# Expert lists whose row buffers come free after the transposes, and a reordered cross attention batch

## The edit

**Experts.** POOL copies the token numbers and weights of each list out of `rows_in` into two tables that hold all 16 lists, `slot_ids` and `slot_weights` (`keep_meta`). The scatters and `weigh_output` read the tables. A load of list `l` now waits for the transposes and the two copies of list `l - 3` and no longer for its scatters. `load_output(0)` moves from list 11 to list 13 and waits for the scatters of the first 8 lists. ACT issues one Silu on a column that nobody reads, ahead of the stage.

**Cross attention.** The input's norm (batch `b + 2`) moves to the front: DVE's statistics to the start of unit 0, POOL's `xn2` from unit 2 to unit 0 (ahead of the experts' norm), PE's transpose and the two halves from unit 3 to unit 2. `xT2_hi` and `xT2_lo` get two buffers. DVE packs the keys ahead of the second maximum, PE's context keys and ACT's copy of them move from unit 2 to unit 3, the output transpose and the logits go behind the fourth unit's scores on PE and behind `padded` on DVE.

```diff
@@ block.sync: loads
             for l in range(LISTS):
                 if l >= 3:
-                    wait_sent(2 * (l - 3) + 1)
-                if l == NE + 3:
+                    sp.wait_ge(xg_in_bank, 2 * (l - 3) + 2)
+                    sp.wait_ge(meta_taken, 2 * (l - 3) + 2)
+                if l == NE + 5:
+                    wait_sent(2 * NE - 1)
                     load_output(0)
@@ block.gpsimd: scatters
+            def keep_meta(l):
+                k = l // NE
+                pool.wait_ge(rows_loaded[l % 3], 16 * (l // 3 + 1))
+                nc.gpsimd.tensor_copy(slot_ids[:, l, :], rows_in[:, l % 3, :, ROW - 1 - k].bitcast(I32)).then_inc(meta_taken, 1)
+                nc.gpsimd.tensor_copy(slot_weights[:, l, :], rows_in[:, l % 3, :, k * (ROW - 1)]).then_inc(meta_taken, 1)
+            for l in range(3):
+                keep_meta(l)
             for n in range(UNITS_OF_ROWS):
                 l, c, e, k, first, tiles = unit_of(n)
+                pool.wait_ge(meta_taken, 2 * l + 2)
                 pool.wait_ge(y_ready, n + 1)
                 for j in range(tiles):
-                    row = rows_in[:, l % 3, first + j, :].bitcast(I32)
...
+                if c == 0 and l + 3 < LISTS:
+                    keep_meta(l + 3)
@@ block.vector: weigh_output
+                dve.wait_ge(meta_taken, 2 * l + 2)
+                weight = slot_weights[:, l, first:first + tiles]
@@ block.scalar: cross attention, and ahead of the experts
-                    if g == 2 and valid(1):
+                    if g == 3 and valid(1):
                         n = b + 1
                         act.wait_ge(ca_keys_in_bank, n + 1)
...
+                    if g == 2 and valid(2):
+                        act.wait_ge(ca_xT_in_bank, b + 3)
+                        if valid(-3):
+                            act.wait_ge(ff_xT_taken, b - 2)
+                        nc.scalar.activation(xT2_hi[:, parity, :], ps[7][:, 0:P], ACT.Copy, scale=X2_SCALE).then_inc(ca_xT_high, 1)
...
+            nc.scalar.activation(idle[:, :], neg_half[:, :], ACT.Silu)
@@ block.vector: cross attention, behind the unit's maximum
+                    if g == 2 and valid(2):
+                        dve.wait_ge(ca_xT_high, b + 3)
+                        nc.vector.scalar_tensor_tensor(out=xT2_lo[:, parity, :], in0=ps[7][:, 0:P], scalar=X2_SCALE,
...
@@ block.tensor: cross attention
+                    if g == 2 and valid(2):
+                        pe.wait_ge(ca_norm, b + 3)
+                        if not valid(0):
+                            pe.wait_ge(sa_residual, NB + b - 1)
+                        nc.tensor.transpose(ps[7][:, 0:P], xn2[:, :], ident[:, :]).then_inc(ca_xT_in_bank, 1)
...
                     if g == 3:
                         if valid(-3):
                             pe.wait_ge(ff_xT_taken, b - 2)
+                        if valid(2):
+                            pe.wait_ge(ca_xT_taken, b + 3)
...
-                        if g > 0:
-                            apply_values(b - 1, g - 1)
+                    if valid(-1) and g > 0:
+                        apply_values(b - 1, g - 1)
```

More of the change, by code:

```diff
@@ L261, in build @@
         xg = sb("xg", [P, 2, 2, CAPACITY], F16)
+        slot_ids = sb("slot_ids", [P, LISTS, LT], I32)
+        slot_weights = sb("slot_weights", [P, LISTS, LT])
+        idle = sb("idle", [P, 1])
         rows_in = w1[:, :, :, :, :].rearrange("p a i h e -> p (a i h e)").bitcast(F32)[:, 0:3 * LT * ROW].rearrange(
@@ L694, in cross_attention @@
                             "p (h e) -> p h e", e=E2), ACT.Copy, scale=1.0 / QKV_SCALE).then_inc(ca_v_taken, 1)
[L695 to L698, removed]
-                        if valid(-2):
-                            act.wait_ge(ca_zT_in_bank, b - 1)
-                        nc.scalar.activation(xT2_hi[:, :], ps[7][:, 0:P], ACT.Copy, scale=X2_SCALE).then_inc(ca_xT_high, 1)
+                    if g == 3 and valid(1):
+                        n = b + 1
+                        act.wait_ge(ca_keys_in_bank, n + 1)
+                        nc.scalar.copy(kT2[:, n % 3, :, 0:P], ps[5][:, :].rearrange(
+                            "p (t k) -> p t k", t=4)).then_inc(ca_keys_taken, 1)
                     if valid(-1):
@@ L1395, in cross_attention @@
                         last.then_inc(ca_zq_in_bank, 1)
-                    if g == 2 and valid(1):
+                    if g == 2 and valid(-3):
+                        pe.wait_ge(ff_norm, b - 2)
+                        pe.wait_ge(ca_residual, b - 2)
+                        nc.tensor.transpose(ps[7][:, 2 * P:3 * P], xn3[:, :], ident[:, :]).then_inc(ff_xT_in_bank, 1)
+                    if g == 2 and valid(2):
[3 more added lines that the diff above has]
+                        nc.tensor.transpose(ps[7][:, 0:P], xn2[:, :], ident[:, :]).then_inc(ca_xT_in_bank, 1)
+                    if g == 3 and valid(1):
+                        if valid(-2):
+                            pe.wait_ge(ca_normalised, b - 1)
+                        else:
+                            pe.wait_ge(ca_q_packed, n + 1)
+                        for k, (xs, w) in enumerate(((xT2_hi, w2_hi), (xT2_hi, w2_lo), (xT2_lo, w2_hi))):
+                            last = mm(ps[near][:, 0:P], xs[:, n % 2, :], w[:, 2, :], k == 0, k == 2)
+                        last.then_inc(ca_v_in_bank, 1)
+                    if g == 3 and valid(1):
                         pe.wait_ge(ca_context_keys, n + 1)
@@ L1402, in cross_attention @@
                         last.then_inc(ca_keys_in_bank, 1)
-                    if g == 2 and valid(-3):
-                        pe.wait_ge(ff_norm, b - 2)
-                        pe.wait_ge(ca_residual, b - 2)
-                        nc.tensor.transpose(ps[7][:, 2 * P:3 * P], xn3[:, :], ident[:, :]).then_inc(ff_xT_in_bank, 1)
-                    if g == 3 and valid(1):
-                        if valid(-2):
-                            pe.wait_ge(ca_normalised, b - 1)
-                        else:
-                            pe.wait_ge(ca_q_packed, n + 1)
-                        for k, (xs, w) in enumerate(((xT2_hi, w2_hi), (xT2_hi, w2_lo), (xT2_lo, w2_hi))):
-                            last = mm(ps[near][:, 0:P], xs[:, :], w[:, 2, :], k == 0, k == 2)
-                        last.then_inc(ca_v_in_bank, 1)
+                    if valid(0):
+                        scores(b, g)
+                    if g == 0 and valid(-2):
+                        apply_values(b - 2, UNITS - 1)
+                    if valid(-1):
+                        transposed_scores(b - 1, g)
                     if g == 3:
```

109 lines of the change are left out of this document (44 added, 65 removed).

## The computation

```python
x = x + attn(layernorm(x))            # causal, 16 heads of 64, own ln_w/ln_b, biases
x = x + xattn(layernorm(x), ctx)      # 16 heads of 8; keys and values: 128 of ctx and 128 of x
x = x + ffn(layernorm(x))             # 8 experts, top 2, capacity 640 slots per choice and expert

# xattn, for each sequence
q, k, v = split(x @ w_qkv.T)
k, v = concat([extra_k, k]), concat([extra_v, v])
out = softmax(q * 8 ** -0.5 @ k.T) @ v
return out @ w_proj.T + b_proj

# ffn, all 4096 tokens together
probs = softmax(x @ gate_w.T); top_p, top_i = top_k(probs, 2)
w = top_p / (sum(top_p) + 1e-9)
keep = rank_of_token_in_its_expert < 640      # a rank for each of the two choices
out[token] += w * (silu(x @ gate_e.T) * (x @ up_e.T)) @ down_e.T   # for kept pairs
```

## The kernel as it stood

| | us |
|---|---|
| Median of 3 runs | 1139.51 (1137.63 to 1140.44) |
| The profiled execution | 1138.84 |
| Its span, first to last instruction | 1137.1 |
| PE busy | 903.4 (79%) |
| DVE busy | 761.8 (67%) |
| ACT busy | 604.8 (53%) |
| POOL busy | 519.5 (46%) |

### Profiler output for the unedited kernel

How to read it: one execution, slowest core, us unless ns; L and a number is a source line. 1 busy time by engine, 2 the same in 40 slices (tenths; PEclk the granted TensorE clock), 3 DMA queues, 4 the chain that set the end, 5 groups by cost and what they waited for, 6 DMA issues and landing times.

```text
span 1137.1 us, 29575 instructions
## 1 busy us (share of the span) xinstructions
PE 903.4 (79%) x11543; PEld 710.5 (62%) x11543; DVE 761.8 (67%) x1899; ACT 604.8 (53%) x1390; POOL 519.5 (46%) x877
## 2 busy tenths in 40 slices
PE   5899999999999996988888888888884555552570
PEld 4688888888888785666666666666663444442450
DVE  4888878888788875677877877877766433332352
ACT  2666666666666664666656666666552432221230
POOL 4444444444445453245357465475556223332333
PEclk9999999999999999899999999999986767676775
DMA  9940000000000000000001000010400111113115
GB/s 205 173 132 2 2 2 2 2 2 2 2 2 2 2 1 11 11 16 11 12 20 35 11 28 23 18 33 17 127 21 31 46 39 41 44 39 104 40 45 166
DMA packets 54494, 43.28 MB, mean 38 GB/s; under 512 B 10004, under 2 KB 48203, under 8 KB 54357
## 3 DMA queue, kind: packets, MB, share of 16 engines
q1 hardware_dynamic: 49408, 32.94, 12.1%
q0 software_dynamic: 4608, 8.30, 2.3%
q10 hardware_dynamic: 340, 0.14, 0.1%
HBM read 21.46 MB, written 21.12 MB: 37 GB/s over the span
## 4 chain that ended last, share of the span: by engine, by line
DVE 44%; PE 27%; issue 13%; DMA 8%; POOL 4%; ACT 2%; SPq 1%; POOLq 0%; DVEq 0%; ACTq 0%
PE ps L1150 23%; DVE nmax L1012 9%; DVE nmax L775 6%; DVE rsum L782 5%; DMA w<-slots 4%; POOL y_part L602 4%; DVE zT L808 3%; DVE kT L825 3%; DMA y_part<-wo_all,w 3%; DVE raw_gu L820 2%; DVE kT L912 2%; DVE q_part L912 1%; DVE rinv L785 1%; PE ps L1473 1%; DVE xT L792 1%
## 5 line engine op out<-in xcount | busy, mean ns | idle before, releaser
L1012 DVE TENSOR_REDUCE nmax<-ps 128x2 f32<-128x512 f32 x256 | 163.8, 682 | 36.6 <-PE ps L1150 35.7
L708 ACT ACTIVATE probsT<-ps 128x512 f32<-128x512 f32 x256 | 139.5, 601 | 57.5 <-PE ps L1150 55.3
L602 POOL DMA_INDIRECT y_part<-wo_all,w x80 | 79.7, 996 | 157.2 <-DVE wo_all L1102 128.5
L635 ACT ACTIVATE probs<-ps,nmax 128x128 f32<-128x128 f32 x512 | 143.3, 383 | 10.7 <-DVE nmax L775 10.7
L1150 PE MATMUL ps<-probsT,va 128*32 128x128 f32 x2048 | 139.1, 278 | 5.2 <-ACT zT L713 5.2
L480 POOL TENSOR_TENSOR probs<-probs,rinv 128x512 f32<-128x512 f32 x128 | 133.1, 1040 | 17.8 <-DVE rinv L785 17.8
L629 ACT COPY probsT<-ps 128x512 f32<-128x512 f32 x128 | 75.2, 588 | 100.0 <-PE ps L1201 99.9
L1150 PEld LDWEIGHTS ps<-probsT,va 128*32 128x32 f32 x2048 | 104.8, 111 | 23.4 <-issue 16.2
L775 DVE TENSOR_REDUCE nmax<-ps 128x4 f32<-128x512 f32 x128 | 83.4, 673 | 38.8 <-PE ps L1150 38.8
L1150 PE MATMUL ps<-xT_hi,w 128*128 128x128 f16 x1024 | 98.7, 222 | 7.0 <-DVE raw_gu L820 5.0
L1473 PE MATMUL ps<-ident_h,w 128*128 128x128 f16 x160 | 19.4, 273 | 103.7 <-DMA w<-slots 102.7
(11 more groups left out here) (219 smaller groups left out, 2338.4 us busy)
## 6 DMA issues: line engine op xcount, KB each, us to landing
slots<-blank SPq DMA_DIRECT2D x1, 5200.0 KB, 43.2
w<-slots SPq DMA_DIRECT2D x16, 325.0 KB, 2.8
y_part<-blank SPq DMA_DIRECT2D x2, 2048.0 KB, 31.2
ctx_row<-in_ctx SPq DMA_DIRECT2D x32, 128.0 KB, 2.0
raw_gu<-y_part SPq DMA_DIRECT2D x16, 256.0 KB, 4.6
out_x<-x_all SPq DMA_DIRECT2D x8, 256.0 KB, 4.4
y_part<-wo_all,w POOLq DMA_INDIRECT x80, 2.2
slots<-rows,slot POOLq DMA_INDIRECT x64
```

Source lines behind the costliest of these rows:

```text
L602: nc.gpsimd.indirect_dma_start(y_part[k], bass.IndirectOffsetOnAxis(ap=row[:, ROW - 1 - k:ROW - k], axis=0), y_sb[:, n % YB, j, :], None, ...
L635: last = nc.scalar.activation(probs[:, u, i * P:(i + 1) * P], ps[u][:, i * P:(i + 1) * P], ACT.Exp, bias=nmax[:, u, i:i + 1])
L708: last = nc.scalar.activation(probsT[:, 2 * (t % 2) + a, :], ps[2 + a][:, :], ACT.Exp)
L1012: last = nc.vector.reduce_max(nmax2[:, b % 2, t:t + 2, l + a], ps[a][:, :].rearrange("p (t k) -> p t k", t=2), AX_X, negate=True)
```

## Expected

Expert loads waiting for scatters, one round of 14.5 us per list, were taken as the bound, beside cross attention's steps. Saving 106.2 and 12 us from 1137.1 gave a span of 1018.9, forecast 1021 us, range 1006 to 1046.

## Measured

New time over old: 0.9109, so faster.

The kernel before took 1139.75 us in this comparison (median of 4 runs, 1137.63 to 1140.44), the changed one 1036.59 us (4 runs, 1035.96 to 1039.54). The ratio is 0.9109, 95% interval 0.9092 to 0.9126. The profiled execution has a span of 1035.3 us. The forecast was 1021 us, with 1006 to 1046 around it.

The account below looks back on a forecast made before the run.

Parts of the forecast that it names:

- The sum: Whole kernel: span 1137.1 less 106.2 (experts) and 12 (cross attention) gives 1018.9 us, forecast 1021 us; chance 0.54.
- The round of loads and scatters: Expert stage: loads no longer wait for scatters, so the 14.5 us round per list ends; 106.2 us saved.
- What is late next, POOL: Expert stage: POOL's 80 scatters, 105.2 us, plus copies at 0.4 us a list, 5.2 us, set the stage at 110.4 us.
- a rival at 21 us: Expert stage: dense DVE work slows each POOL scatter to 1238 ns, 21 us more, 1042 us; chance 0.08.
- PE's clock in the experts: Expert stage: full clock counted on; rival, PE's side sets the pace at a falling clock, 1054 us, chance 0.15.
- First scatter, idle Silu, tail: Expert stage's ends: first scatter stays at 903.38, idle Silu worth 0, the 17.2 us behind the last scatter stay.
- List 13: Expert stage: PE may wait some 4 us for rows, counted 0; rival, POOL runs dry, 1028 us, chance 0.12.
- Cross attention, a step without scatters: Cross attention: DVE newly waits 0.8 us for `k_sub`, PE's waits shrink, 0.45 us a step saved.
- Cross attention, a step with row scatters: Cross attention: experts' norm comes about 1.5 us later, yet the gain comes out alike.
- The fall of the clock: Cross attention rival: PE's clock falls to 1.2 GHz in that stage, 280 us lost, about 1310 us; chance 0.02.
- The joined steps: Cross attention's joined steps: reordered but keep their chain, counted 0 with 2 us either way.

Follow-up runs that it names:

- e7: Kernel before with the tables and POOL's copies, but loads still waiting for scatters: 1142.76 us, ratio 1.0044.
- e1: Kernel before with the expert edits alone, cross attention as before: 1031.39 us, ratio 0.9073.
- e5: Changed kernel with `h_lo` written by an operation of one SBUF input instead of two: 1027.63 us, ratio 0.9039.
- e4: Changed kernel with the last tile of each unit's output not scattered, 48 scatters instead of 80: 1011.51 us, ratio 0.889.
- e2: Kernel before with the cross attention edits alone, experts as before: 1140.93 us, ratio 1.0024.
- e3: Changed kernel with unit 0's row scatter sent together with unit 1's, behind the experts' norm: 1015.6 us, ratio 0.8925.
- e9: Changed kernel with row scatters behind the experts' norm, keys' pack behind the second maximum, joined steps' context keys transposed a unit earlier: 1007.03 us, ratio 0.8852.
- e8: e3 with PE's context-key transposes and ACT's copy of them back in unit 2, in the joined steps only: 1012.01 us, ratio 0.8905.

## Review

### Why the prediction was right and where it was not

The sum missed by 16 us. Against the forecast span of 1018.9 us the measured 1035.3 has 14.2 us more ahead of the first scatter (905.55 where 891.4 was forecast), 2.0 in the scatters and 0.1 behind them.

**The round of loads and scatters: right.** A load that no longer waits for scatters ends the round. e7 shows it from the other side: with the tables and the old wait the round stays. 106.2 us were forecast; 104.2 less in the scatters' stretch, and 107.1 by e1's times.

**What is late next, POOL: right, with three terms off that nearly cancel.** A scatter and its gap take 1.276 us (0.97 + 0.30) where it isn't held up, not 1.319; 79 of them and a last one are 101.8 us, 3.4 under the forecast. A copy takes 0.2 us but the pair hides partly in the gap before the next scatter, 0.18 us a list instead of 0.4: 2.3 us, 2.9 under. Against that stand the 7.4 us by which DVE's operations hold up scatters and copies, and 0.9 us more, 0.5 of them in two scatters beneath `add_output` that e5 still has and the rest spread; behind the first scatter POOL never stood over 0.31 us for DVE. I had weighed the holding up as a rival at 21 us and in the sum at nothing; the mechanism was real at about a third of that size. The 1.319 itself held a part of it, since the 18.46 us it was read from the earlier trace rows had a scatter of 1.38 us in them. The trace of before had the rival's evidence: four of its 80 output scatters take over 1.1 us, up to the 1391 ns of the earlier trace rows, and all four begin beneath `h_lo`. I compared the medians of the earlier trace rows and didn't look at them. That the stretch came out within 2.0 us of the forecast is partly luck: 6.3 us too much in two terms stand against 8.3 that were left out.

**PE's clock in the experts: right that it is not the limit.** It stayed at 0.91 instead of 1.00, but e4 shows the other engines at 5.6 us a list, where 6.4 us were forecast at full clock.

**First scatter, idle Silu, tail: right.** The table load was covered: ACT's wait ahead of the first Silu is 2.69 instead of 1.38 us and the Silu comes 7.1 us after the first load is issued, 7.2 before. The stretch from the last copy into `padded` to that load is 38.8 instead of 40.8 us, and that is not the change's but goes with the clock. Ten us of it, from 1 us behind that copy, before and after:

```profile
845.00:855.00 10.00, 8.82 (x104) 6.55 (x104) 2.92 (x16) 4.50 (x9) 2.27 (x5) 0.66 0.01 2
```

```profile
849.00:859.00 10.00, 8.46 (x133) 6.54 (x132) 4.58 (x25) 5.41 (x10) 2.28 (x5) 1.00 0.01 2
```

In the seven kernels whose clock stays at 1.00 there, the stretch is 38.1 to 39.2 us; in the four where it falls (before, e2, e3, e9) it is 40.8 to 42.0. e3 and e8 have the same code there and are one of each. So 2 us of the gain between the two profiled executions are chance.

**List 13: right.** PE waited 6.9 us for its rows, and POOL's stock of units covered it; POOL scattered on with gaps of 0.30 us.

**Cross attention, a step without scatters: right.** 0.51 us saved against 0.45 forecast; DVE's wait for `k_sub` is 0.75 (forecast 0.8), and the second maximum starts 4.21 us after the first, with 4.24 forecast.

**Cross attention, a step with row scatters: wrong, and the step of the argument that failed.** "These steps paid for POOL before too, and the gain comes out alike" was a sentence without a row. I had worked out that the experts' norm comes 1.5 us later there and not asked who waits for it. PE does, with its whole queue behind, 1.7 us. Before, with that norm ahead of the input's norm on POOL, the same steps lost 0.8 us to other steps; now they lose 1.2 by the wait and another 1.5 in the mean where the clock falls. Forecast for the ten: 4.5 us saved; measured: 8.4 lost.

**The fall of the clock: the rival's mechanism, at a small part of its size.** I had a fall to 1.2 GHz only as something that takes hold of the whole stage, 280 us. It comes in short stretches behind single waits (668 to 673 us above), and costs about 1.5 us each time.

**The joined steps: wrong by size.** Counted at 0 within 2 us; 3.4 us lost between the two profiled executions, 2.2 in the mean over all kernels with the old and the new order. I followed no queue across the joint; PE's key transposes, moved a unit later, hold POOL's copies, and these hold self attention's last `probs` (e8).

### What to carry to other kernels

When a step is moved ahead on an in-order engine, look at what it is moved past in the fullest iteration, not in the one drawn up in detail, and name the engine that waits for the thing pushed back; here a norm moved ahead of an indirect DMA and of another norm turned a forecast gain of 5 us into a loss of 8, and one line that put the DMA behind both took it back. A buffer that is freed only because two small columns of it are still needed is worth a copy of these columns, if the wait on it is dropped too: 104 us against 4 us lost with the copy alone (e7). Where GpSimd's DMAs set the pace, count the VectorE operations with two SBUF inputs beneath which they begin.

### What the runs showed of the hardware

- In a stretch in which PE was 85 to 90% busy at a granted clock of 1.00, one wait of 1.7 us could be followed by a fall to 0.50 in fully busy work. Not always: by the lengths of the steps in 6 of 10 such steps here, and in 7, 6 and 4 of 10 in e2, e4 and e5 with the same order of cross attention. In e3's steps, with waits of 0.4 us, it stood at 1.00. What decides whether it falls stays open.
- A GpSimd indirect DMA of 128 rows takes 0.97 us with 0.30 us between two, and 1.18 to 1.74 us (13 scatters) when it starts beneath a VectorE `TENSOR_TENSOR` with both inputs in SBUF and over 0.3 us of that are left; it then ends 0.84 to 0.86 us after that operation. All 13 began 0.06 us or more behind the operation's start; one that began 0.02 us behind it took 0.97 us, and so did those that began ahead of it. A copy of 5 elements a partition that starts beneath it takes up to 0.95 instead of 0.2 us (e5 against the changed kernel). Beneath a `TENSOR_REDUCE` of the same length and shape neither happens.
- Two small GpSimd copies between indirect DMAs cost 0.18 us, not their 0.4: they take up most of the gap that stands there anyway.
